# Attention scores over 32 rows of a head, one head in a PSUM bank, and queries built once per batch

### What is the reference?

```python
xn = layernorm(x)                                  # x: (16, 512, 128)
latent = xn @ Wc_down                              # 64 wide
q = (latent @ Wq_up).reshape(B, T, 16, 8)          # 16 heads of 8
k, v = split(latent @ Wkv_up)                      # one k and v (8 wide) for all heads
att = softmax(causal(einsum('bthd,bsd->bhts', q, k) / sqrt(8)))
attn = (att @ v).reshape(B, T, 128) @ Wc_proj
ffn = layernorm(top-2-of-8 experts(xn), 128 -> 512 -> gelu -> 128) * gamma + beta
out = x + attn + ffn
```

### What does the change do?

Keys lose the zero padding (`kt`), and a score matmul contracts over its head's 32 rows alone. A bank holds one head. The units become 12 per path: three kinds of query tiles or key tiles, each for four heads, issued in four groups of three per path, the exp path two heads on from the max path. All 128 query channels of a batch are projected at once, split, written to DRAM in four copies of rows per head (high, high, low, zero), and read back per step into the 32-row layout. The rows of the maximum move in 2 transfers a step, not 8. The zero fill of the expert buffer moves from ScalarE's to GpSimd's queue, the low part of the queries is subtracted per batch, the mixing of a batch comes every 7/3 steps, not every 5/2, and its gathers are issued in two halves.

```diff
-MX_UNITS = ((0, 0, 4), (1, 0, 2), (1, 2, 2)) + tuple((i, g, 1) for i in (2, 3) for g in range(G))
-EX_UNITS = tuple((i, g, 1) for i in (0, 1) for g in range(G)) + ((2, 0, 2), (2, 2, 2), (3, 0, 4))
+UNITS = (((0, 0), (2, P)), ((3, 0),), ((1, 0),))
+EXP_UNITS = (((0, 0),), ((1, 0), (3, T - P)), ((2, 0),))
+NU = G * len(UNITS)
+PV_ORDER = (0, 1, 3, 2)
+def head_mx(w):
+    return w % G
+def head_ex(w):
+    return (w + 2) % G
-LAG = dict(xa=0, kv=1, kd=2, q=3, mx=4, m=5, ex=6, pvl=7, pvT=7, yT=11, c=12)
-PER_BATCH = ("xa", "kv", "kd", "yT", "c")
+LAG = dict(xa=0, q=1, kv=1, qd=2, ql=3, mx=4, m=5, ex=6, pvl=7, pvT=7, yT=11, c=12)
+PER_BATCH = ("xa", "q", "kv", "qd", "yT", "c")
-EARLY = {8: 0, 10: 1, 12: 2, 14: 3}
+EARLY = {8: 0, 10: 1}
+EARLY_POOL = {12: 1}
+EARLY_SP = {2: 0, 13: 2}
-MOE_AT = tuple(FFN_AT + 1 + (b * 5) // 2 for b in range(NB))
+MOE_AT = tuple(FFN_AT + 1 + (b * 7) // 3 for b in range(NB))
...
 (sync: transfers)
+                b = at(u, "qd")
...
+                    sp.dma_start(qd[b % 2, :, 0, :, :], qh[:, :].bitcast(F32)).then_inc(s_qd[b % 2], 16)
+                    sp.dma_start(qd[b % 2, :, 1, :, :], qh[:, :].bitcast(F32)).then_inc(s_qd[b % 2], 16)
...
+                    sp.dma_start(qd[b % 2, :, 2, :, :], ql[:, :].bitcast(F32)).then_inc(s_qd[b % 2], 16)
+                n = at(u, "ql")
...
+                    sp.dma_start(qs[:, n % 4, :].bitcast(F32), qd[b % 2, j * G:(j + 1) * G, :, :, :]).then_inc(s_qs[n % 4], 16)
...
                     for r in range(2):
-                        for i in range(TT):
-                            sp.dma_start(qs[R_MAX + r:P:32, n % 4, bass.ts(i, P)].bitcast(F32),
-                                         ms[r * G * TT + i:(r + 1) * G * TT:TT, n % 2, :].bitcast(F32))\
-                                .then_inc(s_mrow[n % 4], 16)
+                        sp.dma_start(qs[R_MAX + r:P:32, n % 4, :].bitcast(F32), ms[r * G * TT:(r + 1) * G * TT, n % 2, :].bitcast(F32))\
+                            .then_inc(s_mrow[n % 4], 16)
...
 (tensor: max_scores, exp_scores, order of a step)
-                    pe.matmul(o, qs[:, n_mx % 4, bass.ts(i, P)], kpad[:, kb, g0:g0 + gn, 0:cols], start=True, stop=True,
-                              skip_group_check=True).then_inc(s["mx_ps"], 1)
+                    for i, first in UNITS[w // G]:
+                        cols = (i + 1) * P
+                        t = pe.matmul(ps[:, bank, first:first + cols], qs[r, n_mx % 4, bass.ts(i, P)], kt[r, kb, 0:cols],
+                                      start=(first == 0), stop=True, skip_group_check=True)
+                    t.then_inc(s["mx_ps"], 1)
...
-                    for h in range(gn):
-                        pe.matmul(o[:, h, :], kpad[:, kb, g0 + h, bass.ts(i, P)], qs[:, n_ex % 4, i * P:T],
-                                  start=(h == 0), stop=False, skip_group_check=True)
+                    for i, first in EXP_UNITS[w // G]:
+                        pe.matmul(ps[:, bank, first:first + T - i * P], kt[r, kb, bass.ts(i, P)], qs[r, n_ex % 4, i * P:T],
+                                  start=(first == 0), stop=False, skip_group_check=True)
...
-                units(0)
+                units(0, 1, 2)
                 pv(2, "pvl")
-                units(1)
                 max_rows()
-                units(2)
-                pv(3, "pvl")
-                units(3)
+                units(3, 4, 5)
                 q_proj()
-                units(4, 5)
+                units(6, 7, 8)
                 pv(0)
-                units(6)
                 pv_turn()
-                units(7, 8)
-                units(9)
+                units(9, 10, 11)
                 extra()
-                units(10)
                 pv(1)
+                pv(3)
```

More of the change, by code:

```diff
@@ L57 @@
 C_CAUSALT = C_CAUSAL + P
-C_LOWQ = C_CAUSALT + P
-C_LOWK = C_LOWQ + 1
+C_KONE = C_CAUSALT + P
+C_LOWK = C_KONE + 1
 C_HALF = C_LOWK + 1
@@ L71, with exp_cols @@
 R_MAX = 3 * DH
-MX_UNITS = ((0, 0, 4), (1, 0, 2), (1, 2, 2)) + tuple((i, g, 1) for i in (2, 3) for g in range(G))
-EX_UNITS = tuple((i, g, 1) for i in (0, 1) for g in range(G)) + ((2, 0, 2), (2, 2, 2), (3, 0, 4))
-NU = len(MX_UNITS)
-assert len(EX_UNITS) == NU
+UNITS = (((0, 0), (2, P)), ((3, 0),), ((1, 0),))
+EXP_UNITS = (((0, 0),), ((1, 0), (3, T - P)), ((2, 0),))
+NU = G * len(UNITS)
 RING = 3
[L79 to L90, removed]
+PV_ORDER = (0, 1, 3, 2)
+EX_DONE = {i: G * (1 + c) for c in range(len(EXP_UNITS)) for i, _ in EXP_UNITS[c]}
+PP_AT = (0, T, 2 * T)
+PP = 2 * T + T // 2
+assert NU % RING == 0
+def head_mx(w):
+    return w % G
+def head_ex(w):
+    return (w + 2) % G
+def exp_cols(c):
+    i, first = EXP_UNITS[c][-1]
+    return first + T - i * P
+ROW_DMAS = 16 * 2
+QUERY_DMAS = 16 * 3
 NX = 4
@@ L151, in build @@
         masked = sb("masked", [P, RING, T], BF16)
-        wsth = sb("wsth", [P, NJ + 1, P], F32R)
-        wstl = sb("wstl", [P, NJ + 1, P], F32R)
+        wsth = sb("wsth", [P, 2, P], F32R)
+        wstl = sb("wstl", [P, 2, P], F32R)
         xa = sb("xa", [P, 2, 2, T], F32R)
-        kpad = sb("kpad", [P, 2, G, T], F32R)
+        kt = sb("kt", [P, 3, T], F32R)
         kh = sb("kh", [P, T], F32R)
-        kf = sb("kf", [P, T], F32R)
         kvs = sb("kvs", [P, T])
@@ L160, in build @@
         qh = sb("qh", [P, T], F32R)
+        ql = sb("ql", [P, T], F32R)
         qr = sb("qr", [P, T])
@@ L169, in build, with pp_tile @@
         ms = sb("ms", [2 * G * TT, 2, P], F32R)
-        pp = sb("pp", [P, G * sum(T - i * P for i in range(TT))])
+        pp = sb("pp", [P, G, PP])
         ident = cst[:, C_ID:C_ID + P]
-        def pp_tile(i):
-            first, cols = G * sum(T - j * P for j in range(i)), T - i * P
-            return pp[:, first:first + G * cols].rearrange("p (g c) -> p g c", g=G)
+        def pp_tile(g, i):
+            c = EX_DONE[i] // G - 1
+            first = PP_AT[c] + dict(EXP_UNITS[c])[i]
+            return pp[:, g, first:first + T - i * P]
         scope_r = ExitStack()
@@ L184, in build @@
         wfold = R("wfold", [P, D + 2 * DH])
-        wst = R("wst", [P, NJ + 1, P])
+        wst = R("wst", [P, 2, P])
         wgv = R("wgv", [P, RC])
@@ L255, in build @@
         s = {n: sem(f"s_{n}") for n in names}
-        s_kpad = [sem(f"s_kpad{i}") for i in range(2)]
+        s_qd = [sem(f"s_qd{i}") for i in range(2)]
+        s_qs = [sem(f"s_qs{i}") for i in range(4)]
         s_mrow = [sem(f"s_mrow{i}") for i in range(4)]
@@ L313, in _ @@
             sp.dma_start(bet[:, :], beta.rearrange("(a d) -> a d", a=1).to_broadcast([P, D])).then_inc(ld["bet"], 16)
-            sp.wait_ge(s["kz"], 2)
+            sp.wait_ge(s["zt"], 1)
             for par in range(2):
-                for g in range(G):
-                    sp.dma_start(kpad[32 * g + R_MAX:32 * g + R_MAX + 2, par, g, :].bitcast(F32), ones[:, :].bitcast(F32))\
-                        .then_inc(ld["ones"], 16)
+                sp.dma_start(qd[par, :, 3, :, :], zt[:, 0:T]).then_inc(ld["qz"], 16)
             def attn_in(b):
@@ L350, in step @@
                     attn_in(b)
+                b = at(u, "qd")
+                if b is not None:
+                    sp.wait_ge(s["qh"], b + 1)
+                    if b >= 2:
+                        sp.wait_ge(s_qs[NJ - 1], 16 * (b - 1))
+                    sp.dma_start(qd[b % 2, :, 0, :, :], qh[:, :].bitcast(F32)).then_inc(s_qd[b % 2], 16)
+                    sp.dma_start(qd[b % 2, :, 1, :, :], qh[:, :].bitcast(F32)).then_inc(s_qd[b % 2], 16)
+                    sp.wait_ge(s["ql"], b + 1)
+                    sp.dma_start(qd[b % 2, :, 2, :, :], ql[:, :].bitcast(F32)).then_inc(s_qd[b % 2], 16)
+                n = at(u, "ql")
+                if n is not None:
+                    b, j = n // NJ, n % NJ
+                    if j == 0:
+                        sp.wait_ge(s_qd[b % 2], QUERY_DMAS * (b // 2 + 1))
+                    if n == 0:
+                        sp.wait_ge(ld["qz"], 16 * 2)
+                    if n >= 4:
+                        sp.wait_ge(s["ex_ps"], (n - 3) * NU)
+                    sp.dma_start(qs[:, n % 4, :].bitcast(F32), qd[b % 2, j * G:(j + 1) * G, :, :, :]).then_inc(s_qs[n % 4], 16)
                 n = at(u, "m")
@@ L385, in _ @@
                     .then_inc(s_xw[b % NXT], 16)
-                if b in EARLY:
-                    step(EARLY[b])
-            for u in range(len(EARLY), STEPS):
+                if b in EARLY_SP:
+                    step(EARLY_SP[b])
+            for u in range(3, STEPS):
                 if u == FFN_AT:
@@ L495, in max_scores @@
                 def max_scores(w):
-                    i, g0, gn = MX_UNITS[w]
-                    cols = (i + 1) * P
-                    kb = (n_mx // NJ) % 2
+                    g, bank = head_mx(w), PS_MX + w % RING
+                    r = slice(32 * g, 32 * g + 32)
+                    kb = (n_mx // NJ) % 3
                     if w == 0:
-                        pe.wait_ge(s["qs"], n_mx + 1)
-                        if n_mx % NJ == 0:
```

(151 more changed lines are left out.)

42 lines of the change are left out of this document (12 added, 30 removed).

### What did one profiled run look like?

How to read it: one execution, slowest core, us unless ns; L and a number is a source line. 1 busy time by engine, 2 the same in 40 slices (tenths; PEclk the granted TensorE clock), 3 DMA queues, 4 the chain that set the end, 5 groups by cost and what they waited for, 6 DMA issues and landing times. The chain is left out here.

```text
span 1201.3 us, 21990 instructions
## 1 busy us (share of the span) xinstructions
PE 1074.4 (89%) x7147; PEld 705.5 (59%) x7147; DVE 703.3 (59%) x2962; ACT 647.7 (54%) x1274; POOL 517.4 (43%) x520
## 2 busy tenths in 40 slices
PE   4757789999999999999999999997989899989970
PEld 4734446566666667777777776564656555555540
DVE  7647787777777721111111127876887877877821
ACT  3314457767666743333333347665676677665750
POOL 8621045765765411111111104645554655544545
PEclk9997899999999999999999999998999999998985
DMA  8464011211211144444444414020110111110111
GB/s 241 169 254 172 19 31 60 75 51 54 75 53 51 62 181 150 149 150 150 150 149 150 152 69 132 20 62 26 56 44 22 60 34 49 55 29 24 33 40 35
DMA packets 68672, 106.22 MB, mean 88 GB/s; under 512 B 10880, under 2 KB 37952, under 8 KB 68560
## 3 DMA queue, kind: packets, MB, share of 16 engines
q1 hardware_dynamic: 52880, 54.73, 14.5%
q0 software_dynamic: 13808, 39.88, 9.8%
q10 hardware_dynamic: 1872, 10.22, 2.1%
HBM read 59.14 MB, written 41.42 MB: 84 GB/s over the span
## 5 line engine op out<-in xcount | busy, mean ns | idle before, releaser
L933 DVE CUSTOM_DVE_ANT_0 masked<-later,ps 128x128 bf16<-128x128 f32 (+3 forms) x1024 | 445.4, 483 | 142.8 <-PE ps L507 137.0
L675 ACT ACTIVATE pp<-ps 128x512 f32<-128x512 f32 (+1 forms) x704 | 371.8, 560 | 239.6 <-PE ps L537 236.1
L507 PE MATMUL ps<-kpad,qs 128*128 128x512 f32 (+1 forms) x704 | 316.3, 452 | 56.4 <-DVE nm L933 30.5
L523 PE MATMUL ps<-qs,kpad 128*128 128x512 f32 (+3 forms) x1024 | 279.0, 324 | 4.0 <-DMA qs<-ms 2.7
L507 PEld LDWEIGHTS ps<-kpad,qs 128*128 128x128 f32 x704 | 136.5, 194 | 196.7 <-issue 82.1
L661 ACT ACTIVATE hb<-ps,wt 128x512 f32<-128x512 f32 x156 | 106.7, 687 | 174.1 <-PE ps L459 169.6
L523 PEld LDWEIGHTS ps<-qs,kpad 128*128 128x128 f32 x1024 | 186.2, 192 | 21.0 <-ACT pp L675 4.4
L548 PE MATMUL ps<-pp,vv 128*32 128x512 f32 (+3 forms) x2048 | 193.1, 450 | 1.0 <-ACT pp L675 1.0
L1106 POOL TENSOR_TENSOR qs<-qr,qh 128x512 fp32r<-128x512 f32 x64 | 82.0, 1282 | 213.1 <-ACT qr L640 147.7
L537 PE MATMUL ps<-causal_t,ident_b 128*128 128x128 bf16 (+2 forms) x704 | 158.3, 255 | 0.0
L469 PE MATMUL ps<-wt,hb 128*128 128x128 f32 x1248 | 145.6, 275 | 0.0
(11 more groups left out here) (122 smaller groups left out, 1048.3 us busy)
## 6 DMA issues: line engine op xcount, KB each, us to landing
xs<-zt ACTq DMA_DIRECT2D x13, 768.0 KB, 9.3
xg<-xs SPq DMA_DIRECT2D x39, 256.0 KB, 2.8
xs<-yo SPq DMA_DIRECT2D x39, 256.0 KB, 2.0
xr<-in_L_attn_x_dram SPq DMA_DIRECT2D x32, 256.0 KB, 5.2
xhl<-xt SPq DMA_DIRECT2D x16, 512.0 KB, 2.9
xa<-xhl SPq DMA_DIRECT2D x16, 512.0 KB, 3.7
qs<-ms SPq DMA_DIRECT2D x512, 2.0 KB
out_dram<-xr SPq DMA_DIRECT2D x16, 256.0 KB, 2.3
```

The source lines that it names most:

```text
L507: pe.matmul(o, qs[:, n_mx % 4, bass.ts(i, P)], kpad[:, kb, g0:g0 + gn, 0:cols], start=True, stop=True, skip_group_check=True).then_inc(s[" ...
L523: pe.matmul(o[:, h, :], kpad[:, kb, g0 + h, bass.ts(i, P)], qs[:, n_ex % 4, i * P:T], start=(h == 0), stop=False, skip_group_check=True)
L675: act.activation(pp_tile(i)[:, g0:g0 + gn, :], ps[:, PS_EX + w % RING, 0:gn * cols].rearrange("p (g c) -> p g c", g=gn), ACT.Exp, scale=SC ...
L933: r = dve.tensor_tensor_reduce(out=masked[:, w % RING, part], in0=later[:, T - cols:T], in1=ps[:, PS_MX + w % RING, part], scale=-1.0, sca ...
```

### What were the times without the change?

| | before |
|---|---|
| time, median of 3 runs (lowest to highest) | 1206.52 us (1202.37 to 1209.22) |
| profiled execution: own time / span | 1203.39 / 1201.3 us |
| PE (TensorE) busy | 1074.4 us, 89% |
| DVE (VectorE) busy | 703.3 us, 59% |
| ACT (ScalarE) busy | 647.7 us, 54% |
| POOL (GpSimd) busy | 517.4 us, 43% |
| mean granted clock of TensorE | 0.965 of full speed |

### What was expected?

TensorE was taken to bound the attention stages, with VectorE becoming an equal limit. Savings of 46 us in the first and 52 us in the second gave 1206.5 - 98 = 1108, taken as 1112 us, between 1060 and 1175.

### What happened to the run time?

New time over old: 1.038, so slower.

The changed kernel takes 1251.84 us (1248.67 to 1254.49) against 1205.39 us: 1.038 times as long, interval 1.034 to 1.042. The forecast was 1112 us. (1205.39 us is the median of the runs made beside the changed kernel's, hence not the 1206.52 us above.)

The account below looks back on a forecast made before the run.

Parts of the forecast that it names:

- TensorE sets the pace: Attention stage before the experts: TensorE limits, busy 120.00 of 120 us at full clock, one step taking 11.36 us.
- Row groups overlap by two, so 2.4 us of a step go: Score matmuls: neighbours on different groups of 32 rows run side by side, at least in pairs, saving 2.4 us a step.
- 63 us of durations of P times V in 13.8 us busy: P times V matmuls before the change: 104 x 605 ns in 13.8 us busy, taken as proof that small matmuls overlap.
- TensorE then needs about 9.3 us: Attention step: from 11.36 us, less 2.4 and 0.6, plus some 0.4 and perhaps 0.5; 98 us of TensorE per 120.
- The 0.5 us put for these changes: Attention step on TensorE: changes of array shape give back perhaps 0.5 us.
- the forecast 98: Both attention stages: total saving in us, 46 over some 290 of the first and 52 over some 400 of the second.
- Start, experts and tail hardly move: Outside the attention stages: times stay nearly as they were, so the whole saving comes from the two stages.
- VectorE as an equal limit, 88% busy: Attention stages: VectorE limits equally, 88% busy; 101 us in place of 120, and 139 in place of 160 with mixing.
- The way to a slower kernel near 1250 us: Row groups fail to overlap, or pauses halve TensorE's clock; extras cost 0.7 us in each of 64 steps; slower: 0.09.

### Why was the prediction wrong?

**The main cause.** Score matmuls that contract over 32 of the array's rows lowered TensorE's granted clock. In the changed kernel its mean fell from 0.965 to 0.859, which is some 353 us at 1.2 GHz in place of 84 (the start, where the clock was not recorded, left out). With the scores put back to 128 rows (keys padded with zeros) and all else left as changed, the clock was 0.976 and the time 1195.4 us in place of 1251.8. So the 32 rows cost 56 us, more than the whole loss of 46 us; the rest of the change is worth about 10 us. The kernel whose scores fill 128 rows, with a tiny 32-row matmul in each unit, held the clock at 0.988 where the one with 32-row scores, as many changes of the array's shape and the same order had 0.70.

**TensorE sets the pace: right in the main**, before and after. It was busy for 111.66 of 120 us in the first attention stage. Within a step it now waits for banks, as told below.

**Row groups overlap by two, so 2.4 us of a step go: the overlap came, the saving in part.** The first group of a step, 3,072 columns, took 0.72 us where the same group over 128 rows took 1.67. But its three units fill the three banks of each ring, and the next group had to wait for VectorE and ScalarE to empty them: 1.76 us against 1.85 for as many columns, though the clock was full. In three steps of four the third group waited too, 1.96 us against 2.05. Steps that held the clock were 0.6 to 1.25 us shorter than the same steps over 128 rows (11.32 us against 11.91, 9.66 against 10.50, 11.35 against 12.60). The Trainium skill, page "TensorE: Matmul & The Clock Gate", Part 3, says that matmuls on different row groups run concurrently; the trace agrees, with four starts within 0.01 us. The line by which the prediction read an overlap, 63 us of durations of P times V in 13.8 us busy, does not measure one: score matmuls over all 128 rows also last 0.34 us and start every 0.18, so durations add up to more than the busy time in any case.

**"TensorE then needs about 9.3 us" for a step: this step failed, twice.** First, it was summed from durations at full clock and used as if the clock came with it. Sixteen steps of the first stage (221.60 to 422.82 us) took 12.58 us on average, 11.16 before. Second, the sum was short by 0.4 to 2 us even in the steps without a fall of the clock, which took 9.66 to 11.35 us: the overlap saved less, as just told, projections and turns now wait for the bank they share (0.61 and 0.62 us before two projections at 251.77 and 256.63 us), and the array changes shape in each of the four groups. The 0.5 us put for these changes had no row behind it; at the 0.20 us per pair that a later run showed, four pairs make 0.8 us, an estimate. Three of the four kinds of step occur at full clock in the changed kernel: 11.35, 9.66 and 11.32 us, against 11.35, 10.66 and 11.55 before. So with the clock held some 0.4 us of a step would have gone, an estimate of 26 us over 64 steps and not the forecast 98; the clock turned that into a loss.

**"Start, experts and tail hardly move": wrong for the tail.** What follows the last turn of the maxima took 37.3 us, 57.9 before. Up to that turn the changed kernel lost 70 us in the profiled executions (1213.5 us against 1143.4), and the shorter tail gave back 20 of them.

**VectorE as an equal limit, 88% busy: wrong, as a consequence.** It was busy for 74.30 of 120 us, 62%. Over the stage it waited for scores; within a step TensorE waited for it at the banks.

**The way to a slower kernel near 1250 us: the right price by luck, and the wrong reason.** The prediction gave it 0.09, and 0.7 us for each of 64 steps for more matmuls and changes of shape; the loss was 46 us, 0.73 us a step. It had the lower clock follow from pauses of TensorE, or the loss from row groups that do not overlap. Pauses were not needed for the lower clock, and the overlap was lost only in part. With the overlap taken away over 32 rows (the exponentials on the same head as the maxima, each mask behind its own scores) the kernel took 1733.7 us, and the clock was 0.57 over 120 us in which TensorE was busy all the time. With the same order over 128 rows it took 1153.9 us at 0.98. And with the scores put back to 128 rows alone TensorE had pauses, 114.62 of 120 us busy, at a clock of 1.00.

**Other reasons that were tried and fell.** More streaming does not bring the clock back: two useless matmuls of 128 rows in each group raised it from 0.859 to between 0.886 and 0.901 only, and the time to 1304.9 us. The changes of shape between 32-row scores and 128-row masks do not lower it: forced into the 1153.9 us kernel by a tiny 32-row matmul in each unit, they cost 97 us at clock 0.988. What is left between a run at 0.70 and one at 0.988, with the same order, as many changes of shape and nearly the same time for a unit at full clock (0.60 and 0.56 us for 256 columns per path), is how many rows the score matmuls fill. The rows need not do useful work: 96 of the 128 keys' rows are zeros. The Trainium skill ties the lower clock to an idle TensorE ("TensorE: Matmul & The Clock Gate", Part 1). The trace here does not agree if idle is read as the profile's idle time: PE was busy 120.00 of 120 us at 0.57.

**What stays open.** 64 rows were not tried, nor whether the weights' rows or the streamed rows count, nor what zeros do among the streamed values. Why 32-row scores lower the clock no run shows. Adding matmuls does not fit a plain count of rows: in the first attention stage two of 32 rows in each group left the clock at 0.91, two of 128 rows at 0.87. The earlier mixing of the experts' outputs, likely behind the shorter tail, was not tried alone. What the changed kernel would take at full clock is estimated above from single steps and not measured; no run held the clock up with 32-row scores.

### What carries over to other kernels?

A sum of TensorE durations holds for the clock at which they were read: when a change makes matmuls use fewer rows, ask first what clock the new mix will be granted, and read the clock before the busy share. Count the banks too: units that run side by side fill a ring at once, and the next ones wait for the engine that empties it. On an engine that sets the pace, zero padding to 128 rows can be the faster layout, here 1195 us against 1252. Split a change that bundles parts: the same units in another order, with 128 rows and each mask right behind its scores, gave 1153.9 us, 4.4% under the kernel before.

### What did the runs show of the hardware that was not expected?

- A TensorE that is busy in the profile all the time can still be at half clock: 0.57 over 120 us with scores over 32 rows, 1.00 with 128 rows and as many changes of shape.
- Going from 128 rows to 32 and back cost 0.126 us each time on average (97 us for 768), though the 32-row matmul had only 8 columns; a unit of TensorE grew from 0.36 to 0.56 us. The Trainium skill, page "TensorEngine Tiling (Array Packing)", Key Properties, says that a change of tiling mode drains the engine; these 0.20 us fit that, though the run shows the cost alone and not the drain.

- The place of the masks matters: with 128 rows, the mask right behind its unit's scores and the same head in both paths took the time from 1195.4 to 1153.9 us. Which of the two edits did it was not tried; the wait of TensorE for ScalarE that the timeline of the slower one shows in a step (0.23 us at 266.36 us) is gone in the faster one. It is a part only: the steps of the first stage are 0.85 us shorter on average (10.76 us against 11.60).
